# A transformer block with exact attention: prologue and first attention unit rebuilt, with a two-transfer restack

## What was changed

The scale and shift of a norm are made as columns straight from TensorE (products of 128 weight columns with the condition, the bias added by one more product), where they were made as rows and transposed. The first eight tiles are normalised once, from raw tokens, with one scale and bias; the layernorm that the residual needs is done in unit 0. Only the columns of the first pair of heads of wq, wk and wv are split in the prologue, the rest in unit 0. Unit 0's first eight maxima read q and k in place. Restacked operands keep low and high parts in another order, so that a head takes two transfers instead of four and no copy of the queries. The tables `FIRST_UNIT` and `SELF_UNIT` and the lags are new orders of the same steps; the whole table of `FIRST_UNIT` is not shown.

```diff
-Q_HI, Q_LO, K_HI, K_LO = range(4)
+Q_LO, Q_HI, K_HI, K_LO = range(4)
 FIRST_UNIT = (
-    ("max", 0, 0, 0), ("max", 0, 0, 1), ("max", 0, 0, 2), ("max", 0, 0, 3), ("setup", "rows"), ("v", 0, 0),
-    ("first", 0, 0), ("max", 0, 0, 4), ("max", 0, 0, 5), ("v", 0, 1), ("setup", "columns"), ("scores", 0),
+    ("max", 0, 0, 0), ("max", 0, 0, 1), ("setup", "embed"), ("max", 0, 0, 2), ("max", 0, 0, 3), ("v", 0, 0),
+    ("setup", "tokens0"), ("setup", "rows"), ("first", 0, 0), ("setup", "tokens4"), ("setup", "columns"),
+    ("split", 0), ("max", 0, 0, 4), ("max", 0, 0, 5), ("v", 0, 1), ("scores", 0), ("scores", 1), ("rest", 0),
+    ("max", 0, 0, 6), ("max", 0, 0, 7), ("split", 1), ("split", 2), ("rest", 1), ("scores", 2), ("scores", 3),
...
+    ("values", 0), ("scores", 4), ("q", 1, 0), ("rest", 2), ("scores", 5), ("split", 3), ("values", 1),
...
 SELF_UNIT = (
-    ("scores", 2), ("rest", 0), ("scores", 3), ("rest", 1), ("max", 0, 1, 4), ("max", 0, 1, 5), ("q", 1, 0),
+    ("rest", 0), ("scores", 2), ("max", 0, 1, 4), ("max", 0, 1, 5), ("scores", 3), ("q", 1, 0), ("slot", 0),
...
-SELF_LAGS = {"POOL": {"norm1": 1, "lo": 5, "rest": 1, "norm": 9},
-             "ACT": {"scores": -1, "row": -2, "hi": 5, "q": -1, "out": -1, "norm1": -8},
-             "DVE": {"rest": -4, "v": -1, "k": 2, "values": -2, "q": 1, "normT": -2, "proj": -2, "norm": -3}}
+SELF_LAGS = {"POOL": {"norm1": -1, "lo": 8, "rest": -1, "norm": 12},
+             "ACT": {"scores": -1, "row": 1, "hi": 6, "q": -2, "out": 1, "norm1": -8, "v": -2},
+             "DVE": {"rest": -4, "v": -6, "k": -4, "values": -2, "q": 1, "normT": -2, "proj": 1, "norm": -3}}
...
-        self.restack_dmas = 4
+        self.restack_dmas = 2 if self.kt > 1 else 4
...
     def attention(self):
...
-            if 0 < t <= TPB:
-                self.norm("hi", t - 1)
-                self.norm("lo", t - 1)
-            if t == 4:
-                self.add("setup", what="keys")
-            if t == 6:
+            if t >= 2:
+                self.norm("hi", t - 2)
+                self.norm("lo", t - 2)
+            if t in (1, 3, 5):
+                self.add("first_pair", c=t // 2)
+            if t == TPB:
                 first_item("q", 0, 2)
-            if t == 7:
                 first_item("k", 0, 4)
         first_item("q", 1, 2)
         first_item("k", 1, 4)
-        self.add("setup", what="tokens")
-        self.add("setup", what="embed")
-        self.add("split", c=2)
-        self.add("split_low", c=2)
-        self.add("split", c=3)
+        self.add("setup", what="ones")
...
             def restack(ai, g):
...
-                    moves = [(hb[0:DH, QS:QM + 1, :], queries(a, g, 0)[rows, :].unsqueeze(1).to_broadcast([DH, 2, S]))]
                     if ai == 0:
-                        moves += [(hb[0:DH, KH:KL + 1, :], ST[rows, K_HI:K_LO + 1, :]),
-                                  (hb[DH:P, QS:KH + 1:KH - QS, :], ST[rows, Q_LO:K_HI + 1, :]),
-                                  (QD[DH:P, h, :], ST[rows, Q_HI, :])]
-                        if g:
-                            sp.wait_ge(s.maxed, a.max_items * (2 * g - 1 + h))
+                        moves = [(hb[0:DH, QS:KH + 1:KH - QS, :], ST[rows, Q_HI:K_HI + 1, :]),
+                                 (hb[DH:P, :, :], ST[rows, :, :])]
...
             def embed(i):
-                for k in range(KC):
-                    last = mm(embedded[i], condT[:, k, :], nw[:, i, k, :], start=(k == 0), stop=(k == KC - 1))
+                for c in range(4):
+                    o = PV_[1][:, (4 * i + c) * B:(4 * i + c + 1) * B]
+                    for k in range(KC):
+                        mm(o, nw[:, i, k, c * P:(c + 1) * P], condT[:, k, :], start=(k == 0), stop=False)
+                    last = mm(o, nbr[:, i, :], identf[0:4, c:c + 1].to_broadcast([4, B]), start=False, stop=True)
                 last.then_inc(emb_mm, 1)
...
                 elif kind == "max":
...
-                    if t == 0:
+                    if (ai, g, h) == (0, 0, 0):
+                        if t == 0:
+                            pe.wait_ge(s.qk_hi, a.qk_items)
+                    elif t == 0:
                         pe.wait_ge(s.heads[h], 16 * a.restack_dmas * (g + 1) + CREDIT)
...
+                    if (ai, g, h) == (0, 0, 0):
+                        for i in range(2):
+                            last = mm(m[:, i * HALF:(i + 1) * HALF], ST[0:DH, Q_HI, t * P:(t + 1) * P],
+                                      ST[0:DH, K_HI, i * HALF:(i + 1) * HALF], start=True, stop=True)
...
             def first_norm(n):
...
+                if n < TPB:
+                    act.wait_ge(x_cols, n // 4 + 1)
+                    A(nrm[:, n % 2, :], xr[:, n, :], ACT.Identity, scale=xnorm[:, 0, n:n + 1],
+                      bias=xnorm[:, 1, n:n + 1]).then_inc(nrm_done, 1)
+                    return
...
+            def first_scale(g):
...
+                G.tensor_scalar(xtmp[:, 0, c], xmv[:, c, 1], 1.0 + EPS, EPS * EPS, ALU.mult, ALU.add).then_inc(x_prod, 1)
+                G.tensor_tensor(xnorm[:, 2, c], xmv[:, c, 0], mi, ALU.mult).then_inc(x_prod, 1)
+                pool.wait_ge(x_prod, 2 * g + 2)
+                G.tensor_tensor(xnorm[:, 0, c], xtmp[:, 0, c], mh, ALU.pow).then_inc(x_scale, 1)
+                pool.wait_ge(x_scale, g + 1)
+                G.tensor_tensor(xnorm[:, 1, c], xnorm[:, 2, c], xnorm[:, 0, c], ALU.mult).then_inc(x_cols, 1)
...
+            def pair_low(n):
+                dve.wait_ge(pair_hi, n + 1)
+                V.scalar_tensor_tensor(out=first_pair(W[:, n, 1, :]), in0=first_pair(raw[:, n, :]), scalar=WS,
+                                       in1=first_pair(W[:, n, 0, :]), op0=ALU.mult, op1=ALU.subtract).then_inc(pair_done, 1)
...
             token_stats(0)
             token_stats(4)
-            norm_x(0)
-            embedding(0, 1)
-            dve.wait_ge(emb_T, 1)
-            columns(0, 1, M_[1])
-            split(0)
-            norm_x(4)
+            columns(0, 1)
```

More of the change, by code:

```diff
@@ L79 @@
-SELF_UNIT = (
-    ("scores", 2), ("rest", 0), ("scores", 3), ("rest", 1), ("max", 0, 1, 4), ("max", 0, 1, 5), ("q", 1, 0),
[L81 to L97, removed]
@@ new lines @@
+    ("setup", "tokens"), ("row", 0, 0), ("q", 1, 1), ("max", 0, 1, 0), ("max", 0, 1, 1), ("scores", 6),
+    ("scores", 7), ("scores", 8), ("k", 1, 0), ("scores", 9), ("setup", "tokens8"), ("values", 2), ("rest", 3),
+    ("max", 0, 1, 2), ("max", 0, 1, 3), ("k", 1, 1), ("scores", 10), ("scores", 11), ("scores", 12),
+    ("max", 0, 1, 4), ("max", 0, 1, 5), ("scores", 13), ("scores", 14), ("rest", 4), ("max", 0, 1, 6),
+    ("max", 0, 1, 7), ("rest", 5), ("norm1", 0), ("rest", 6), ("values", 3), ("v", 1, 0), ("row", 0, 1),
@@ new lines @@
+    ("scores", 15), ("values", 4), ("values", 5), ("max", 1, 0, 0), ("max", 1, 0, 1), ("normT1", 0), ("hi1", 0),
+    ("values", 6), ("rest", 7), ("scores", 16), ("scores", 17), ("rest", 8), ("v", 1, 1), ("norm1", 1), ("lo1", 0),
+    ("scores", 18), ("values", 7), ("max", 1, 0, 2), ("max", 1, 0, 3), ("scores", 19), ("scores", 20),
+    ("values", 8), ("rest", 9), ("scores", 21), ("scores", 22), ("max", 1, 0, 4), ("max", 1, 0, 5), ("scores", 23),
+    ("scores", 24), ("values", 9), ("normT1", 1), ("rest", 10), ("scores", 25), ("rest", 11), ("hi1", 1),
@@ new lines @@
+    ("scores", 26), ("max", 1, 0, 6), ("max", 1, 0, 7), ("scores", 27), ("values", 10), ("rest", 12),
+    ("scores", 28), ("values", 11), ("lo1", 1), ("scores", 29), ("row", 1, 0), ("scores", 30), ("values", 12),
+    ("rest", 13), ("rest", 14), ("max", 1, 1, 0), ("max", 1, 1, 1), ("scores", 31), ("rest", 15), ("values", 13),
+    ("out", 0, 0), ("values", 14), ("max", 1, 1, 2), ("max", 1, 1, 3), ("values", 15), ("scores", 32),
+    ("scores", 33), ("out", 0, 1))
+SELF_UNIT = (
+    ("rest", 0), ("scores", 2), ("max", 0, 1, 4), ("max", 0, 1, 5), ("scores", 3), ("q", 1, 0), ("slot", 0),
+    ("slot", 1), ("scores", 4), ("values", 0), ("rest", 1), ("scores", 5), ("q", 1, 1), ("slot", 2), ("rest", 2),
+    ("values", 1), ("scores", 6), ("scores", 7), ("k", 1, 0), ("scores", 8), ("rest", 3), ("values", 2),
+    ("rest", 4), ("scores", 9), ("k", 1, 1), ("scores", 10), ("norm1", 0), ("scores", 11), ("rest", 5),
+    ("max", 0, 1, 6), ("max", 0, 1, 7), ("scores", 12), ("projB", 0), ("rest", 6), ("scores", 13), ("slot", 3),
+    ("slot", 4), ("values", 3), ("row", 0, 1), ("rest", 7), ("scores", 14), ("v", 1, 0), ("scores", 15),
+    ("values", 4), ("values", 5), ("normT1", 0), ("slot", 5), ("max", 1, 0, 0), ("max", 1, 0, 1), ("scores", 16),
+    ("slot", 6), ("norm", 0), ("scores", 17), ("values", 6), ("scores", 18), ("rest", 8), ("v", 1, 1), ("hi1", 0),
+    ("scores", 19), ("values", 7), ("max", 1, 0, 2), ("max", 1, 0, 3), ("normT", 0), ("lo1", 0), ("projA", 0),
+    ("slot", 7), ("slot", 8), ("rest", 9), ("scores", 20), ("scores", 21), ("values", 8), ("hi", 0), ("norm1", 1),
```

(188 more changed lines are left out.)

53 lines of the change are left out of this document (17 added, 36 removed).

## What the kernel has to compute

```python
def adaln(x, t, w, b):
    scale, shift = jnp.split(t @ w + b, 2, axis=-1)
    return layernorm(x) * (1.0 + scale) + shift

def block(x, t, context, ...):           # mha: q, k, v, softmax(q k / 8) v, output projection
    h1 = adaln(x, t, norm1_w, norm1_b)
    x = mha(h1, h1, attn1_*) + x         # self attention, 1024 keys
    h2 = adaln(x, t, norm2_w, norm2_b)
    x = mha(h2, context, attn2_*) + x    # cross attention, 77 keys
    h3 = adaln(x, t, norm3_w, norm3_b)
    return glu_ff(h3, ff_*) + x

x = x + block(layernorm(x), cond[:, None, :], ctx, ...)
x = x + ffn(layernorm(x), w1, b1, w2, b2)   # rmsnorm, quantised activations and ternary weights
```

## Baseline

| | before |
|---|---|
| time, median of 3 runs (lowest to highest) | 1178.13 us (1175.37 to 1179.8) |
| profiled execution's own time | 1173.22 us |
| its span | 1171.3 us |
| TensorE (PE) busy | 1074.6 us, 92% of the span |
| VectorE (DVE) busy | 828.4 us, 71% |
| GpSimd (POOL) busy | 692.8 us, 59% |
| ScalarE (ACT) busy | 603.5 us, 52% |
| mean granted TensorE clock | 0.983 |

### Its profile

One profiled execution on the slowest core, in us unless ns is written; L12 is line 12 of the kernel. 1 busy time (PEld: TensorE's weight loads), 2 busy tenths in 40 slices (PEclk: granted clock), 3 DMA queues, 4 the chain that ended last, 5 costly groups with the idle time before them and its releaser, 6 DMA issues.

```text
span 1171.3 us, 30607 instructions
## 1 busy us (share of the span) xinstructions
PE 1074.6 (92%) x12740; PEld 687.5 (59%) x12740; DVE 828.4 (71%) x1365; ACT 603.5 (52%) x1112; POOL 692.8 (59%) x641
## 2 busy tenths in 40 slices
PE   4689899999999999999999999899899979999996
PEld 1345555656656656656556566567677756756664
DVE  6577768667556567577685676858778876787887
ACT  3445455554454454454454545544445444258578
POOL 5657876766665667677676667446535633533433
PEclk9699999999999999999999999999999999999998
DMA  8340211220220202202202203123434253000001
GB/s 293 68 122 11 65 37 29 65 49 18 65 47 20 65 15 52 65 2 65 65 2 64 56 11 100 52 45 74 132 74 89 60 131 127 1 1 10 11 19 37
DMA packets 44414, 67.72 MB, mean 58 GB/s; under 512 B 11971, under 2 KB 22895, under 8 KB 44021
## 3 DMA queue, kind: packets, MB, share of 16 engines
q1 hardware_dynamic: 42973, 65.10, 22.3%
q10 hardware_dynamic: 1304, 0.66, 0.2%
HBM read 20.63 MB, written 2.10 MB: 19 GB/s over the span
## 4 chain that ended last, share of the span: by engine, by line
PE 67%; DVE 15%; DMA 7%; ACT 5%; issue 4%; POOL 1%; SPq 0%; ACTq 0%; DVEq 0%; POOLq 0%
PE outs L798 9%; PE scores L863 9%; PE scores L864 8%; PE outs L775 6%; DMA head_operands<-neg_max_rows 5%; DVE neg_max L1801 5%; PE scores L924 5%; PE outs L938 4%; PE outs L885 3%; PE outs L887 3%; PE outs L886 3%; PE mixed L820 2%; PE outs L808 2%; ACT exps L1205 2%; DVE exps_rest L1816 2%
## 5 line engine op out<-in xcount | busy, mean ns | idle before, releaser
L1531 POOL TENSOR_TENSOR exps_rest<-exps 128x1024 f16<-128x1024 f32 (+1 forms) x297 | 512.6, 1731 | 292.4 <-ACT exps L1205 292.0
L1205 ACT ACTIVATE exps<-scores 128x512 f32<-128x512 f32 (+1 forms) x576 | 322.1, 596 | 230.7 <-PE scores L864 207.4
L863 PE MATMUL scores<-head_operands 128*128 128x512 f16 (+1 forms) x576 | 220.1, 382 | 20.0 <-DMA head_operands<-neg_max_rows 18.0
L885 PE MATMUL outs<-values,exps 128*128 128x65 f16 (+1 forms) x2176 | 227.8, 193 | 0.9 <-POOL exps_rest L1531 0.8
L886 PE MATMUL outs<-values,exps 128*128 128x64 f16 (+1 forms) x2176 | 227.4, 192 | 0.0
L887 PE MATMUL outs<-values,exps_rest 128*128 128x65 f16 (+1 forms) x2176 | 227.0, 194 | 0.0
L885 PEld LDWEIGHTS outs<-values,exps 128*128 128x128 bf16 (+1 forms) x2176 | 201.5, 98 | 41.4 <-issue 11.7
L864 PE MATMUL scores<-head_operands 128*128 128x512 f16 (+1 forms) x576 | 219.3, 381 | 0.0
L886 PEld LDWEIGHTS outs<-values,exps 128*128 128x128 bf16 (+1 forms) x2176 | 201.2, 98 | 21.5
L887 PEld LDWEIGHTS outs<-values,exps_rest 128*128 128x128 f16 (+1 forms) x2176 | 201.1, 97 | 0.0
L1801 DVE TENSOR_REDUCE neg_max<-mixed 128x1 f32<-128x1024 f32 x128 | 155.6, 1216 | 52.2 <-PE mixed L821 51.6
(11 more groups left out here) (209 smaller groups left out, 1788.6 us busy)
## 6 DMA issues: line engine op xcount, KB each, us to landing
head_operands<-qk_pairs SPq DMA_DIRECT2D x128, 256.0 KB, 3.9
query_copies<-qk_pairs SPq DMA_DIRECT2D x32, 128.0 KB, 4.5
head_operands<-qk_pairs SPq DMA_DIRECT2D x32, 128.0 KB, 2.4
stage<-in_L_xcond_ff_w_dram SPq DMA_DIRECT2D x3, 1024.0 KB, 5.1
residual<-in_x_dram SPq DMA_DIRECT2D x4, 512.0 KB, 9.8
stage<-in_L_ffn_w_dram SPq DMA_DIRECT2D x2, 1024.0 KB, 4.9
head_operands<-in_x_dram SPq DMA_DIRECT2D x1, 2048.0 KB, 9.4
out_dram<-head_operands SPq DMA_DIRECT2D x16, 128.0 KB, 1.7
```

Of the source, the lines that this page charges most:

```text
L863: mm(o, kb[:, KH, :], hb[:, QS, :], start=True, stop=False)
L885: mm(o, eb[:, sl], vb[:, DH:VW], start=(kt == 0 and q == 0), stop=False, skip_group_check=True)
L1205: A(E[0:a.ks, c % RING, j * HALF:(j + 1) * HALF], score_bank(a, c, j), ACT.Exp, scale=SCALE).then_inc(s.exps, 1)
L1531: G.tensor_tensor(R[0:a.ks, c % RING, 0:n], e, e.bitcast(BF16).rearrange("p (n two) -> p n two", two=2)[:, :, 1], ALU.subtract).then_inc(s ...
```

## Timing with the edit

The kernel now needs 0.53% less time.

| | before | after |
|---|---|---|
| time, median of 19 runs each (lowest to highest) | 1176.8 us (1167.2 to 1181.93) | 1169.9 us (1165.56 to 1175.93) |
| ratio to before, 95% interval | | 0.9947 (0.9926 to 0.9968) |
| profiled span | 1171.3 us | 1168.0 us |
| TensorE busy | 1074.6 us | 1080.9 us, 93% |
| VectorE busy | 828.4 us | 821.7 us, 70% |

A forecast was written before the change was run, and what follows sets the result against it. Before unit 0 a chain across engines, not TensorE, was taken as the bound; 13 + 4 - 5 = 12 us, plus a few from POOL split and restack, gave 1163 us from 1178.13, range 1149 to 1175 eight times in ten.

The forecast's parts named there:

- The first maximum 13 us earlier: Before unit 0: a shortened chain across engines brings the first row maximum near 30 us, some 13 us earlier than 42.66.
- the wait of 4.7 us for the query copy: Before the first maxima: reading q and k in place removes this wait and the DMA issue before it, about 7 us together.
- the products of q and k, put 6 us earlier: Prologue: with only the first 128 weight columns split ahead, the last q or k comes about 6 us earlier, near 28 us.
- I give back 5 us: Unit 0: moved VectorE work lands among the maxima, where VectorE has some slack, and costs 5 us.
- VectorE's moved work, put at 12 us: Unit 0: three weight remainders, eight token normalisations and statistics of eight more tokens, about 12 us of VectorE.
- 4 us from a high clock: From 40 to 60 us: if TensorE's pause is short, its granted clock stays high and about 4 us may come back.
- I count no change: Units 1 to 15: another order and a two-transfer restack, with TensorE's 13.7 us wait for the row of maxima, change nothing.
- strongest way to the other side: Units 1 to 15: each later unit waits 1.5 us more, 22 us in all, giving 1186 us; slower had chance 0.06.
- "A few" us from the smaller restack and from the weight split that left GpSimd: Dropping the POOL (GpSimd) weight split and restacking with two transfers a head gain a few us beyond the 12 us sum.

## Review

### Why the prediction was wrong

The forecast was 1163 us, a gain of 15; the change measured a ratio of 0.9947 (0.9926 to 0.9968), about 6 us. The direction held by luck: the size did not hold, and the gain that came is not the one that was argued. Places in the traces are given by one instruction that every unit has, the copy of a head's row of maxima.

- **The main cause: the rebuilt prologue and unit 0 lose time, and the new order of the later units wins it back and more.** The new order alone, put into the kernel before, took 1164.48 us, a ratio of 0.9905. With the new order and the two-transfer restack but the old prologue and unit 0, the kernel took 1161.36 us, a ratio of 0.9861 (0.9823 to 0.9899), against 0.9947 for the whole change: the rebuild costs about 10 us. Unit 1's first row of maxima stands at 99.56 us in that kernel and at 109.19 us in the changed one. A single row is good to about 4 us: where only the later units' order was changed, it moved from 102.90 to 100.80 us in the kernel before and from 109.19 to 104.96 us in the changed one.
- **The first maximum 13 us earlier: mostly right.** It came 10.4 us earlier (42.66 to 32.27 us). The norm starts at 8.64 instead of 14.45 us, and the wait of 4.7 us for the query copy is gone; with the issue before it some 7 us went, as forecast. What is missing are the products of q and k, put 6 us earlier: VectorE started on their last part 3.0 us earlier (34.42 to 31.45 us).
- **"I give back 5 us" in unit 0: this is the step that failed.** From a lead of 10.4 us at the first maximum the changed kernel is 6.3 us late at unit 1's row, so nearly 17 us were given back in these two traces. The forecast had no term for the column products of the second and third norm. As rows they took 3.59 us on TensorE, while a restack was being waited for, and some transposes later. As columns they run from 32.52 to 41.37 us, with VectorE idle for 6.86 us behind them. With 2 products instead of 24 the kernel took 1160.0 us, a ratio of 0.9866 (0.9825 to 0.9906), about 9.5 us less than the change, and unit 1's row came 6.2 us earlier. VectorE's moved work, put at 12 us, was 16.4: 5.13 us of norms, 7.65 of weight remainders, 3.6 of statistics. It fills the engine from 50 to 70 us, and TensorE waits 4.8 us at once for a maximum behind it. What this costs is argued, not shown: with 5.1 us of it left out (the remainders' low parts set to zero) the kernel took 1166.36 us, a ratio of 0.9918 (0.9888 to 0.9947), which overlaps that of the change. The rest of the 17 us, some 10, may lie in VectorE's work, in unit 0's new order and lags, or in the granted clock; no run parts them.
- **4 us from a high clock: none came.** The granted clock from 30 to 80 us has a mean of 0.76 in both kernels. TensorE's low level now covers part of the column products and the wait for VectorE. With the old prologue, the new order and the new restack the same mean was 0.86.
- **"I count no change" for units 1 to 15: wrong as well, and it hid the other error.** They gained 11.8 us in the traces, and 9.0 us with the new order alone. With the old order in the changed kernel the time was 1200.04 us (1.020), and the scores' wait for the row of maxima 24.6 us, against 4.4 with the new order and 13.7 before. The forecast's strongest way to the other side, 1.5 us more in each later unit for its row or its transfers, had named that very wait, with the sign turned round.
- **"A few" us from the smaller restack and from the weight split that left GpSimd: open.** TensorE's one wait for that split, 1.9 us before, is gone. The kernel with the order and the restack came out about 5 us below the order alone (0.9861 and 0.9905), within the intervals. The restack was not tried with the old order and the old prologue.

### What to carry to other kernels

Work that is moved has to be priced where it lands. Here 3.59 us of products stood where TensorE was waiting for a restack anyway; as 8.85 us of products between maxima, with VectorE idle behind them, they were worth about 9.5 us of the total. Follow one instruction that every unit has through both traces before a total is explained: it showed here that the stage that was rebuilt lost, and that the stage counted at nothing won. But a row of a single trace moved by up to 4 us behind unchanged code, so what it shows has to be borne out by the times of several runs. An order of steps and a layout of transfers belong together: the old order in the changed kernel took 2% more than before, and the new one gained with either layout.

### What the runs showed of the hardware

Here the price of a thin float32 product hung on which operand was loaded. The lines of the two forms (counts, shortest, median and longest duration in ns), before and after:

```profile
L725 PEld LDWEIGHTS scores<-exps,condT x12: 80/85/129, 7.5 to 36.3; 128*2 128x2 f32 x12
```

```profile
L737 PEld LDWEIGHTS outs<-condT,exps x48: 186/288/338, 8.0 to 40.5; 128*128 128x128 f32 x48
```

With the two condition columns loaded and the weights streamed there are 12 loads for the three norms, with a median of 85 ns; with the weights loaded and two columns streamed, 48 with a median of 288 ns at both levels of the clock, and loads were busy for 8.14 of 8.40 us of the products of two norms. For two norms the first form took 3.59 us at a granted clock of 0.99. The second took 8.85 us in eight groups of three products: a group took 0.84 us while the clock was 0.99, and 1.46 us once it was 0.50. All eight at the high level would be 6.7 us, an estimate from the 0.84. The Trainium skill's page TensorE: Matmul & The Clock Gate (LDWEIGHTS, loading the stationary operand) says that a load's time goes by its columns and not by its rows. The trace agrees: at half clock the bias loads, 128 columns on 4 rows, took 0.50 us for two, and those on 128 rows 0.93 us for four.

VectorE and GpSimd took turns. A weight remainder on VectorE took 2.01 us where it began first, and 3.71 us where a GpSimd remainder of exponentials was ahead of it. That one began at 60.77 us, while VectorE's first was running, and took 2.93 us, where the next of its kind took 1.90; VectorE's second began at 61.86 us and ended 1.87 us after GpSimd's. Beside the remainder at 52.87 us it was GpSimd that was held: two additions from 52.16 us on took 3.31 us, where the median of one is 0.73. These rows look as if each stood still for the other's rest. The Trainium skill's page SBUF — State Buffer (Who interferes with whom) says that a VectorE instruction with two inputs in SBUF contends with a GpSimd instruction that reads SBUF, and that the shared port pair is an exclusive lock; these rows agree, to within 0.2 us.
